# Positional attention on one core: shifts kept as int16, and a new order of one ScalarE step and of one TensorE step

### What is the reference?

```python
def _cope(q, sim, pos_emb):
    G = jax.nn.sigmoid(sim)
    P = jnp.flip(jnp.cumsum(jnp.flip(G, axis=-1), axis=-1), axis=-1)
    P = jnp.minimum(P, T_MAX - 1)
    P_floor = jnp.floor(P)
    P_ceil_i = jnp.ceil(P).astype(jnp.int32)
    P_floor_i = P_floor.astype(jnp.int32)
    E = jnp.einsum('bnc,ct->bnt', q, pos_emb)
    E_ceil = jnp.take_along_axis(E, P_ceil_i, axis=-1)
    E_floor = jnp.take_along_axis(E, P_floor_i, axis=-1)
    w = P - P_floor
    return w * E_ceil + (1.0 - w) * E_floor
...
sim = jnp.einsum('bid,bjd->bij', q, k) * scale
sim = sim + _cope(q, sim, pos_emb)
attn = jax.nn.softmax(sim, axis=-1)
out = jnp.einsum('bij,bjd->bid', attn, v)
```

### What does the change do?

The running sum now adds the sigmoid itself and is capped by a constant, so that it holds the position and not the position less the index. The rounded positions are made into shifts by adding an int16 ramp (the index) where a three-operand instruction joined neighbours before; GpSimd casts the rounded positions, not the shifts; and the tiles' rows shrink from 171 to 162 elements (the tile in PSUM and `keep` stay at 171). ScalarE makes the increments with Relu. In ScalarE's step the slope's copy moves ahead of the second head's weighed values, that head's output scaling and the first head's exponentials follow at once, and `centre` comes after them. In TensorE's step the second head's output product moves ahead of the projection of q and k.

```diff
     W = 171
+    W2 = H1 + 1
...
-        g_sig = sb("g_sig", [P, R, W])
-        lead = sb("lead", [P, R, W])
-        near = sb("near", [P, R, W], I16)
-        shift = sb("shift", [P, R, W], I16)
-        shift_f = sb("shift_f", [P, R, W], BF16)
-        masks = sb("masks", [P, NB, R, W], I16)
+        g_sig = sb("g_sig", [P, R, W2])
+        lead = sb("lead", [P, R, W2])
+        near = sb("near", [P, R, W2], I16)
+        shift = sb("shift", [P, R, W2], I16)
+        near_f = sb("near_f", [P, R, W2], BF16)
+        ramp = sb("ramp", [P, W2], I16)
+        half = sb("half", [P, 1])
+        masks = sb("masks", [P, NB, R, W2], I16)
...
-                pool.iota(cap[:], pattern=[[0, R], [-1, W]], base=TM, channel_multiplier=0,
-                          allow_small_or_imprecise_dtypes=True).then_inc(const_done, 1)
+                pool.memset(cap[:], float(TM)).then_inc(const_done, 1)
...
-                    pool.tensor_copy(shift_f[:, :, 1:H1], shift[:, :, 1:H1]).then_inc(shift_f_ready, 1)
+                    pool.tensor_copy(near_f[:, :, 1:H1], near[:, :, 1:H1]).then_inc(near_f_ready, 1)
...
-                    dve.scalar_tensor_tensor(out=shift[:, :, 1:H1], in0=near[:, :, 0:HOT], scalar=1.0, in1=near[:, :, 1:H1],
-                                             op0=ALU.add, op1=ALU.min).then_inc(shift_ready, 1)
+                    dve.tensor_tensor(shift[:], near[:], ramp[:].unsqueeze(1).to_broadcast([P, R, W2]), ALU.add
+                                      ).then_inc(shift_ready, 1)
...
-                    dve.scalar_tensor_tensor(out=rows[:, :, 1:H1][:, :, ::-1], in0=stay[:, :, ::-1], scalar=1.0,
-                                             in1=rows[:, :, 0:HOT][:, :, ::-1], op0=ALU.add,
-                                             op1=ALU.mult).then_inc(gain_ready, 1)
+                    dve.tensor_tensor(rows[:, :, 1:H1][:, :, ::-1], stay[:, :, ::-1], rows[:, :, 0:HOT][:, :, ::-1],
+                                      ALU.mult).then_inc(gain_ready, 1)
...
-                    act.activation(g, g, ACT.Copy, bias=-0.5, scale=0.5).then_inc(g_ready, 1)
+                    act.activation(g, g, ACT.Relu, bias=half[:], scale=0.5).then_inc(g_ready, 1)
...
+                    if exists(p):
+                        keep_slope(p)
                     if done:
                         keep_weighed(p - 2, 1)
-                    if exists(p):
-                        keep_slope(p)
-                    if soon:
-                        centre(p + 1)
-                    if done:
                         keep_output(p - 2, 1)
                     if exists(p - 1):
                         exponentials(p - 1, 0, (k + 2) % 3)
+                    if soon:
+                        centre(p + 1)
                     if exists(p + 2):
                         keep_qk(p + 2, (k + 2) % 3)
...
+                    if done:
+                        output(p - 2, 1)
                     if exists(p + 2):
                         project_qk(p + 2)
-                    if done:
-                        output(p - 2, 1)
                     if exists(p - 1):
                         project_v(p - 1)
```

More of the change, by code:

```diff
@@ L943, in cope_window_phase @@
         y_sb = sb("y", [P, 2, TB, P])
-        cap = sb("cap", [P, R, W], BF16)
+        cap = sb("cap", [P, R, W2], BF16)
         keep = sb("keep", [P, R, W], BF16)
@@ L962, in cope_window_phase @@
         lead_ready, reach_kept, near_ready, shift_ready = sem("lead_r"), sem("reach"), sem("near_r"), sem("shift_r")
-        shift_f_ready, short_ready = sem("shift_f_r"), sem("short_r")
+        near_f_ready, short_ready = sem("near_f_r"), sem("short_r")
         mask_ready, slope_step, slope_kept = sem("mask_r"), sem("slope_s"), sem("slope_k")
@@ L1031, in _ @@
                 pool.memset(flat(keep[:]), 0.0).then_inc(const_done, 1)
-                pool.iota(cap[:], pattern=[[0, R], [-1, W]], base=TM, channel_multiplier=0,
-                          allow_small_or_imprecise_dtypes=True).then_inc(const_done, 1)
+                pool.memset(cap[:], float(TM)).then_inc(const_done, 1)
                 pool.memset(kT[:], 0.0).then_inc(const_done, 1)
                 pool.memset(g_sig[:], 0.0).then_inc(const_done, 1)
-                pool.memset(shift[:], 0).then_inc(const_done, 1)
+                pool.iota(ramp[:], pattern=[[1, W2]], base=0, channel_multiplier=0,
+                          allow_small_or_imprecise_dtypes=True).then_inc(const_done, 1)
                 pool.wait_ge(const_done, 7)
@@ L1039, in _ @@
                 pool.memset(keep[:, :, 1:H1], 1.0).then_inc(const_done, 1)
-                pool.memset(shift_f[:, :, 0:1], -1.0).then_inc(const_done, 1)
+                pool.memset(near_f[:, :, 0:1], -1.0).then_inc(const_done, 1)
+                pool.memset(half[:], 0.5).then_inc(const_done, 1)
                 pool.memset(g_sig[:, :, 0:1], 4.0 * S).then_inc(const_done, 1)
-                pool.wait_ge(const_done, 11)
+                pool.wait_ge(const_done, 12)
                 def scatter(p):
@@ L1059, in steps_and_fraction @@
                     pool.sem_inc(pool_wait_carried, 1)
-                    pool.tensor_copy(shift_f[:, :, 1:H1], shift[:, :, 1:H1]).then_inc(shift_f_ready, 1)
+                    pool.tensor_copy(near_f[:, :, 1:H1], near[:, :, 1:H1]).then_inc(near_f_ready, 1)
                     pool.wait_ge(gain_ready, p + 1)
-                    pool.wait_ge(shift_f_ready, p + 2)
+                    pool.wait_ge(near_f_ready, p + 2)
                     pool.sem_inc(pool_wait_carried, 1)
-                    pool.tensor_tensor(stay[:], shift_f[:, :, 0:HOT], shift_f[:, :, 1:H1], ALU.subtract).then_inc(stay_ready, 1)
+                    pool.tensor_tensor(stay[:], near_f[:, :, 0:HOT], near_f[:, :, 1:H1], ALU.subtract).then_inc(stay_ready, 1)
                     pool.wait_ge(reach_kept, p + 1)
@@ L1067, in steps_and_fraction @@
                     pool.wait_ge(risen, p + 1)
-                    pool.tensor_tensor(frac[:], lead[:, :, 1:H1], shift_f[:, :, 1:H1], ALU.add).then_inc(frac_ready, 1)
+                    pool.tensor_tensor(frac[:], lead[:, :, 1:H1], near_f[:, :, 1:H1], ALU.add).then_inc(frac_ready, 1)
                     pool.wait_ge(short_ready, p + 2)
@@ L1117, in _ @@
                                           ALU.subtract).then_inc(table_step, 1)
-                dve.wait_ge(const_done, 11)
+                dve.wait_ge(const_done, 12)
                 dve.wait_ge(zeroed, 2)
@@ L1126, in positions @@
                     dve.wait_ge(lead_ready, p + 2)
+                    dve.wait_ge(near_f_ready, p + 1)
+                    dve.sem_inc(wait_carried, 1)
                     dve.tensor_scalar(flat(near[:]), flat(lead[:]), -1.0, 0.5, ALU.mult, ALU.add).then_inc(near_ready, 1)
                     dve.wait_ge(near_ready, p + 2)
-                    dve.wait_ge(shift_f_ready, p + 1)
-                    dve.sem_inc(wait_carried, 1)
-                    dve.scalar_tensor_tensor(out=shift[:, :, 1:H1], in0=near[:, :, 0:HOT], scalar=1.0, in1=near[:, :, 1:H1],
-                                             op0=ALU.add, op1=ALU.min).then_inc(shift_ready, 1)
+                    dve.tensor_tensor(shift[:], near[:], ramp[:].unsqueeze(1).to_broadcast([P, R, W2]), ALU.add
+                                      ).then_inc(shift_ready, 1)
                     dve.wait_ge(shift_ready, p + 2)
@@ L1208, in _ @@
                 start_at_one(act, counted, (wqk_loaded, wv_loaded, wout_loaded, pe_loaded, xb_loaded))
-                act.wait_ge(const_done, 11)
+                act.wait_ge(const_done, 12)
                 def keep_qk(p, k):
@@ L1325, in _ @@
                 pe.wait_ge(table_step, 3 + 2 * (1 + -(-HOT // TM)))
-                pe.wait_ge(const_done, 11)
+                pe.wait_ge(const_done, 12)
                 pe.wait_ge(zeroed, 2)
```

### What did one profiled run look like?

The page is one execution under the profiler, slowest core; times in us unless marked ns, Lnnn a source line. Parts: engine busy times, 40 slices in busy tenths (PEclk is TensorE's granted clock), DMA queues, the critical chain, the costliest instruction groups (busy, mean ns, idle before and its releaser), DMA issues. The chain is left out here.

```text
span 3142.1 us, 48034 instructions
## 1 busy us (share of the span) xinstructions
PE 2609.3 (83%) x12387; PEld 1611.9 (51%) x12388; DVE 2579.9 (82%) x3168; ACT 1969.8 (63%) x3945; POOL 1460.7 (46%) x1329
## 2 busy tenths in 40 slices
PE   4688888888888888888888865995479999998997
PEld 3354545454545444544454544664345555556984
DVE  5799999999999999999999981567668888884556
ACT  2488777887777887778877762442245555553321
POOL 2356555566555565555665550007223333331276
PEclk9889999989998989999999987998689999999999
DMA  6000000000000000000000003112421111112552
GB/s 259 17 26 25 21 20 25 25 25 24 20 23 25 25 25 19 23 25 25 25 23 20 25 20 99 48 54 79 141 86 43 40 42 39 41 38 77 163 152 69
DMA packets 214178, 157.15 MB, mean 50 GB/s; under 512 B 45916, under 2 KB 187986, under 8 KB 212690
## 3 DMA queue, kind: packets, MB, share of 16 engines
q1 hardware_dynamic: 201810, 131.05, 13.7%
q0 software_dynamic: 12288, 25.19, 2.8%
HBM read 80.37 MB, written 58.72 MB: 44 GB/s over the span
## 5 line engine op out<-in xcount | busy, mean ns | idle before, releaser
L1153 DVE COPY_PREDICATED cw_table_ps<-cw_masks,cw_table_ps 128x1024 f32<-128x1024 int16 (+5 forms) x384 | 540.7, 1408 | 51.2 <-DVE cw_table_ps L1153 0.7
L1353 PE MATMUL cw_scores_ps<-cw_kT,cw_qT 128*128 128x512 f32 x1024 | 552.0, 667 | 25.5 <-ACT cw_kT L1220 17.8
L1372 PE MATMUL cw_turn_ps<-ident,cw_probs 128*128 128x128 f32 x2048 | 317.5, 305 | 181.9 <-ACT cw_probs L1280 113.2
L1234 ACT COPY cw_logits<-cw_scores_ps 128x1024 f32<-128x1024 f32 x256 | 259.2, 1012 | 293.4 <-PE cw_scores_ps L1353 293.4
L1852 ACT ACTIVATE la_probsT<-la_turned_ps 128x512 f32<-128x512 f32 x512 | 292.6, 599 | 236.1 <-PE la_turned_ps L1889 226.6
L1372 PEld LDWEIGHTS cw_turn_ps<-ident,cw_probs 128*128 128x128 f32 x2048 | 253.5, 155 | 322.1 <-issue 161.7
L1806 DVE TENSOR_REDUCE la_neg_max<-la_scores_ps 128x1 fp32r<-128x512 f32 x512 | 331.2, 679 | 92.6 <-PE la_scores_ps L1880 80.4
L1280 ACT ACTIVATE cw_probs<-cw_logits,cw_neg_max 128x512 f32<-128x512 f32 x512 | 364.0, 727 | 11.8 <-DVE cw_neg_max L1160 8.9
L1060 POOL CAST cw_shift_f<-cw_shift 128x1280 bf16<-128x1280 int16 x64 | 80.1, 1251 | 588.6 <-DVE cw_masks L1137 588.6
L1353 PEld LDWEIGHTS cw_scores_ps<-cw_kT,cw_qT 128*128 128x128 f32 x1024 | 199.5, 215 | 189.3 <-issue 153.7
L1160 DVE TENSOR_REDUCE cw_neg_max<-cw_logits 128x4 f32<-128x2048 f32 x128 | 290.4, 2270 | 0.0
(11 more groups left out here) (241 smaller groups left out, 5274.7 us busy)
## 6 DMA issues: line engine op xcount, KB each, us to landing
cw_x_batch<-xn_T SPq DMA_DIRECT2D x64, 256.0 KB, 2.4
expert_x<-attn_out SPq DMA_DIRECT2D x6, 2048.0 KB, 28.5
ex_x_in<-expert_x SPq DMA_DIRECT2D x48, 256.0 KB, 3.1
expert_y<-ex_y_out SPq DMA_DIRECT2D x48, 256.0 KB, 2.2
cw_wout<-Wout_dram SPq DMA_DIRECT2D x256, 32.0 KB
la_k_parts<-latent_k SPq DMA_DIRECT2D x96, 64.0 KB, 1.9
la_q_parts<-latent_q SPq DMA_DIRECT2D x384, 16.0 KB
expert_x<-attn_out SPq DMA_DIRECT2D x5, 1024.0 KB, 10.7
```

What stands on the lines that cost most here:

```text
L1153: dve.copy_predicated(rows[:, :, far + 1:H1][:, :, ::-1], masks[:, i, :, far + 1:H1][:, :, ::-1], rows[:, :, 1:H1 - far][:, :, ::-1]).then ...
L1234: act.copy(logits[:, k, b:R:TB, :], scores_ps[:]).then_inc(logits_ready, 1)
L1353: op = pe.matmul(scores_ps[:, h, :], qT[:, k, b * P:(b + 1) * P], kT[:, h], start=True, stop=True)
L1372: op = pe.transpose(turn_ps[:, c % 2, b * P:(b + 1) * P], probs[:, h, b, c], core.ident[:])
```

### What were the times without the change?

| what | value |
|---|---|
| time, median of 3 runs | 3145.76 us (3143.7 to 3152.1) |
| the profiled execution | 3143.88 us, span 3142.1 us |
| busy over the span: PE, DVE, ACT, POOL | 83%, 82%, 63%, 46% |
| 700 to 1300 us, steps of the first attention: PE busy | 505.96 us of 600 |
| the same stretch: DVE busy | 572.88 us |
| the same stretch: ACT busy | 480.89 us |
| the same stretch: POOL busy | 344.00 us |
| granted TensorE clock there | 0.93 |

### What happened to the run time?

The kernel now needs 3.6% more time.

The kernel got slower: 3258.53 us, median of 4 runs (3256.64 to 3269.71), against 3147.07 us (3143.7 to 3152.1); the ratio is 1.036, 95% interval 1.0333 to 1.0388. The profiled execution has a span of 3256.6 us (before 3142.1).

What follows compares the result with a forecast made beforehand. The prediction took the loop of ScalarE and TensorE, tied with VectorE's step, as the bound: about 1.4 us more over some 63 steps, about 90 us, giving 3236 us, 8 in 10 between 3175 and 3305; slower 0.76.

Steps and rivals of the forecast that it cites:

- Two loops tie: First attention's step: VectorE runs back to back and ScalarE with TensorE close an equally tight loop; about 1 us lighter VectorE wins little.
- The loop gets longer by 1.4 us: ScalarE's step: scaling starts 0.25 us later, waiting for the output product, and the 1.17 us centring still follows; about 1.4 us.
- the slack of the old loop: ScalarE and TensorE before the change: next to no slack, as ScalarE hardly ever waits for VectorE (0.8 us in the stretch).
- The clock: TensorE's output product: after idling over 2 us it might run at half clock, losing another 1 us a step, 3300 us.
- The forecast of 90 us: Whole kernel: the loop's growth of about 1.4 us a step over some 63 steps, about 90 us.
- The way to the other side: ScalarE and TensorE have unseen slack or TensorE catches up; VectorE's whole 1 us a step arrives: 3083 us; faster 0.18.

### Why was the prediction right?

The main cause is the order of ScalarE's step. The kernel with only the new orders of ScalarE and TensorE took 3259.0 us, as much as the whole change (3258.5), and the kernel with only the new arithmetic took 3139.5 us, a little less than before (3146.7). Moving one call back, the centring between the copy of the weighed values and the output scaling, brought the changed kernel from 3258.5 to 3181.4 us.

- **Two loops tie.** The prediction held that the loop of ScalarE and TensorE was as long as VectorE's step, so that a lighter VectorE could win little. It was so: by the starts in the trace of before the loop needs an estimated 27.70 us (14.95 from the copies of the turned probabilities to the tanh and 12.75 from there to the next such copies, without the 0.2 that the second exponentials waited for VectorE), a step took 27.90, and the new arithmetic by itself, which takes 0.66 us off the shifts (1492 to 834 ns) and 0.15 off the running sum (3001 to 2851 ns), shortened the step by only 0.07 us, to 27.83. The rest became a wait of VectorE for ScalarE's copy of the slope, 0.78 us a step.
- **The loop gets longer by 1.4 us.** Before, the slope and the centring filled the time that the output product takes on TensorE. After, ScalarE copies the weighed values and waits for the product, 1.45 us a step, and the centring, 1.26 us, comes on top behind the exponentials. From the tanh's end to the copy of q the loop grew by 3.95 - 3.75 + 1.26 = 1.46 us; 1.4 was forecast.
- **What of it shows.** The prediction counted the slack of the old loop as next to nothing; it was 0.20 us, and short steps grew by 29.14 - 27.90 = 1.24 us. That is the first term that was mis-sized, and it would have made 77 us.
- **The clock.** A half clock of TensorE was in the prediction as a possible loss of 1 us a step on the output product, outside the likeliest sum. It came, but its price was paid mostly on another product: in 19 of 62 steps the table product took 3.3 to 4.03 us instead of 2.36, at a granted clock of 0.55 in the 3 us around one of them, and most such steps take 30.81 instead of 29.14 us. These 19 steps make 34 us. Over the 62 steps they and the smaller delays make 29.75 - 29.14 = 0.61 us a step, 38 us. That is the second term, and together (1.24 + 0.61) x 62 = 115 us. The forecast of 90 us lay between 77 and 115, for its two errors have opposite signs; that it came so near is in part luck.
- **The way to the other side** was slack in the loop and the whole of VectorE's saving, 3083 us. Next to nothing of that appeared: with the old orders and the new arithmetic the saving came to 7 us.

How firm this is: the move of the centring is shown by the kernel that moves it back, whose short steps are 27.88 us. The share of the clock is read from the step lengths beside the table products: all steps with a slow one are long and no others are as long. With extra products in the gap ahead of the table, no table product was slow any more and the time fell by 13 us, though TensorE did more; the half clock then fell on the output product (2.07 for 1.16 us), so the 38 us were not won back by an experiment, and what would keep the clock up throughout was not tried. The kernel with only the new orders was measured once; its 3259.0 us lie 112 us above before, where the runs of before spread over 6 us.

### What carries over to other kernels?

Before making the busiest engine lighter, add up the loop that the other engines close among themselves; where both loops tie, the saving turns into a wait. When one engine hands a product to another and needs the answer, put work that nobody waits for between the two, and count what is moved behind it as added to the loop. Look in the trace where a slow TensorE clock falls: on a product with slack it cost nothing here, and on one that the loop waits for it cost nearly all that the product lost, 1.67 us.

### What was not expected of the hardware?

- The half clock was there before as well and cost nothing: in some steps one block of scores took about 3.6 us where the others took 1.88 (3.62 us at 979.89 us of that trace), and the turned probabilities behind it still waited 0.17 us for ScalarE. The mean granted clock of 700 to 1300 us was 0.93 before and 0.96 after; the faster kernel had the lower clock.
- Filling a gap moves the half clock. With the first scores issued twice it left the table products and came up in the output product.
- The centring takes 1365 ns as Relu with its bias in a tile and 1286 ns as Copy with a constant. The Trainium skill, "ScalarE: Activation LUTs", section "What ACT_TABLE_LOAD costs", states about 93 ns more for an operand that is a pointer; the 79 ns here, for both changes together, are near that, and no table load stands in the stretch.
- The int16 add takes 834 ns for 1296 elements a partition where the three-operand form took 1492 ns for 1280. The Trainium skill, "VectorE: DVE Perf Modes", section "What auto-detection actually checks", states that the double rate is taken if every tensor is 16-bit with a step of 1 or -1, for instructions whose fast modes firmware enables. The row of the add agrees (0.64 ns an element), with the ramp repeated over the outer dimension; the three-operand form had int16 tensors with unit step too and took 1.17 ns an element, so being 16-bit was not enough for it.
